# Attention heads packed by DMA into two full chunks ahead of the output projection

**Trace summary.** One profiled execution on the slowest core, in us unless ns is written; L12 is line 12 of the kernel. 1 busy time (PEld: TensorE's weight loads), 2 busy tenths in 40 slices (PEclk: granted clock), 3 DMA queues, 4 the chain that ended last, 5 costly groups with the idle time before them and its releaser, 6 DMA issues.

```text
span 525.9 us, 7726 instructions; the slowest of 8 cores (519.5 to 525.9 us)
## 1 busy us (share of the span) xinstructions
PE 491.0 (93%) x2892; PEld 384.9 (73%) x2892; DVE 355.5 (68%) x731; ACT 200.8 (38%) x366; POOL 190.2 (36%) x219
## 2 busy tenths in 40 slices
PE   7799787998999799999999999999999999999993
PEld 3677563665657454688788888888888888888883
DVE  3569883579974975176768666675766666675776
ACT  4441245655462669433223323232232323232233
POOL 7794012333321432203008855324552355310013
PEclk9999799999999999999999999999999999999998
DMA  7369645002000022200001130111101210000002
GB/s 212 88 139 233 150 91 156 4 5 62 3 2 3 2 63 62 62 1 1 2 1 58 63 121 3 58 62 60 34 29 60 61 60 1 1 1 1 0 1 80
DMA packets 14956, 27.57 MB, mean 52 GB/s; under 512 B 5852, under 2 KB 8552, under 8 KB 14920
## 3 DMA queue, kind: packets, MB, share of 16 engines
q1 hardware_dynamic: 13560, 26.87, 18.7%
q0 software_dynamic: 1152, 0.20, 0.5%
q10 hardware_dynamic: 208, 0.02, 0.0%
HBM read 21.53 MB, written 5.24 MB: 51 GB/s over the span
## 4 chain that ended last, share of the span: by engine, by line
PE 78%; DVE 10%; DMA 4%; ACT 3%; issue 2%; POOL 1%; ACTq 1%; SPq 0%; POOLq 0%; DVEq 0%
PE banks L280 58%; PE banks L1159 10%; PE banks L1261 5%; DVE max L923 3%; PE banks L1163 2%; DMA sums<-attn_raw 2%; ACT probs L1055 1%; PE banks L1134 1%; DMA q_stack<-neg_max 1%; ACT normed L336 1%; DMA x<-in_x 1%; DMA inverse_by_head<-inverse_parts 1%; ACTq L537 0%; DVE xT_lo L744 0%; DVE k_stack L819 0%
## 5 line engine op out<-in xcount | busy, mean ns | idle before, releaser
L280 PE MATMUL banks<-xT_hi,k_stack 128*128 128x512 f32 x544 | 176.7, 396 | 1.0 <-issue 0.8
L280 PEld LDWEIGHTS banks<-xT_hi,k_stack 128*128 128x128 f32 x544 | 102.3, 188 | 24.8 <-issue 1.6
L923 DVE TENSOR_REDUCE max<-banks 128x1 f32<-128x512 f32 (+3 forms) x160 | 93.5, 627 | 28.5 <-PE banks L1163 17.8
L1055 ACT ACTIVATE probs<-banks 128x512 f32<-128x512 f32 (+2 forms) x160 | 82.0, 559 | 78.2 <-PE banks L1163 61.6
L280 PE MATMUL banks<-xT_lo,k_stack 128*128 128x512 f32 x272 | 107.5, 395 | 0.0
L280 PEld LDWEIGHTS banks<-k_stack 128*128 128x128 f32 x816 | 101.9, 190 | 4.3 <-DVE k_stack L844 0.9
L280 PE MATMUL banks<-k_stack 128*128 128x256 f32 x816 | 103.2, 282 | 0.7 <-DVE k_stack L844 0.7
L1079 ACT ACTIVATE probs<-banks 128x512 f32<-128x512 f32 x68 | 40.7, 598 | 162.6 <-PE banks L280 162.5
L838 DVE SCALAR_TENSOR_TENSOR probs<-probs,banks 128x512 f32<-128x512 f32 x68 | 46.7, 687 | 78.5 <-ACT probs L1079 78.4
L695 POOL TENSOR_TENSOR k_stack<-w_stage,one 128x512 fp32r<-128x512 f32 x39 | 45.1, 1155 | 114.2 <-PE banks L280 114.2
L1159 PE MATMUL banks<-q_stack,k_stack 128*128 128x512 f32 (+2 forms) x192 | 64.3, 388 | 5.5 <-DMA q_stack<-neg_max 3.5
(11 more groups left out here) (121 smaller groups left out, 442.1 us busy)
## 6 DMA issues: line engine op xcount, KB each, us to landing
w_stage<-in_w SPq DMA_DIRECT2D x18, 768.0 KB, 5.0
qk_scratch<-qk_hi SPq DMA_DIRECT2D x8, 256.0 KB, 6.1
qk_scratch<-qk_lo SPq DMA_DIRECT2D x8, 256.0 KB, 6.8
q_stack<-qk_scratch SPq DMA_DIRECT2D x12, 128.0 KB, 3.2
k_stack<-qk_scratch SPq DMA_DIRECT2D x6, 256.0 KB, 5.8
out<-x SPq DMA_DIRECT2D x4, 256.0 KB, 2.1
w_stage<-in_place SPq DMA_DIRECT2D x1, 768.0 KB, 10.9
q_stack<-qk_scratch SPq DMA_DIRECT2D x12, 64.0 KB, 3.6
```

The lines of the kernel that those rows point to most:

```text
L280: last = pe.matmul(out, a(c), b(c), start=(c == 0 and n == 0), stop=(c == chunks - 1 and n == 2))
L923: dve.tensor_reduce(m[:, par[0]:par[-1] + 1, pr, i % SUB], heads(step, par, 0, seen(n, i, part)), AX.X, ALU.max).then_inc(s_mx, 1)
L1055: act.activation(pt[:, key % PROBS, 2 * pr + par[0]:2 * pr + par[-1] + 1, 0:w], heads(step, par, wide - w, wide), ACT.Exp, scale=float(DH) ...
```

**Starting point.**

| what | value |
|---|---|
| time, median of 3 (lowest, highest) | 527.24 us (526.42, 543.86) |
| the profiled execution: its time, its span | 527.73 us, 525.9 us |
| TensorE busy | 491.0 us (93%) |
| VectorE busy | 355.5 us (68%) |
| ScalarE busy | 200.8 us (38%) |
| GpSimd busy | 190.2 us (36%) |
| chain that ended last | TensorE 78%, VectorE 10%, DMA 4%, ScalarE 3%, issue 2% |
| HBM traffic | 21.53 MB read, 5.24 MB written |

**Computes.**

```python
def _L0_attn_ref(x, W1, b1, W2, b2):                 # x: 8 x 1024 x 256
    y = jnp.einsum('bse,ef->bsf', x, W1) + b1
    q, k, v = jnp.split(y.reshape(B, S, 16, -1).transpose(0, 2, 1, 3), 3, axis=-1)
    w = jnp.einsum('bhqd,bhkd->bhqk', q, k) / dk     # causal mask, softmax
    ...
    attn = jnp.einsum('bhqk,bhkd->bhqd', w, v).transpose(0, 2, 1, 3).reshape(B, S, E)
    return jnp.einsum('bse,ef->bsf', attn, W2) + b2  # the projection
x = x + _layernorm(_L0_attn_ref(_layernorm(x), L0_attn_W1, L0_attn_b1, L0_attn_W2, L0_attn_b2))
x = x + _layernorm(_L0_ffn_ref(_layernorm(x), ...))  # router, top 8 of 16, experts, shared expert
```

**Patch.** The high and low parts of a half are written to two buffers of their own (the normalized input's, which is no longer needed). For each half, SyncE's queue then issues 8 DMAs (2 parts, 4 heads) that copy each head's 16 rows to its place in two chunks of 128 rows. The projection takes these 2 chunks by three products, 6 in all, and a seventh product of two rows: ones by the two parts of the bias. W2 is loaded without its empty rows. In attention the projection's steps stand 10 units later; in the expert stage two products of the next expert come before the projection, and the steps behind it are in another order.

```diff
-        "norm": ("scale", 2), "scale": ("halves", 2), "halves": ("low", 2), "moments": ("root", 2),
+        "norm": ("scale", 2), "scale": ("halves", 2), "halves": ("low", 2), "low": ("pack", 1), "moments": ("root", 2),
...
-    WAY = [("project", 9), ("project", 12), ("project", 15), ("project", 18), ("moments", 20), ("znorm", 26),
-           ("residual", 33), ("transpose", 49), ("round", 51), ("route", 56), ("tanh", 58),
-           ("by_token", 60), ("choose", 62)]
+    WAY = [("project", 19), ("project", 22), ("project", 25), ("project", 28), ("moments", 30), ("znorm", 36),
+           ("residual", 43), ("transpose", 59), ("round", 61), ("route", 66), ("tanh", 68),
+           ("by_token", 70), ("choose", 72)]
...
-             ("down", 0), *project, ("moments", 1), ("znorm", 1), ("residual", 1), *hidden(2), ("down", 1), *hidden(3),
-             ("transpose", 1), ("round", 1), ("down", 2), ("route", 1), ("tanh", 1), ("down", 3), ("by_token", 1),
+             ("down", 0), *hidden(2), *project, ("moments", 1), ("znorm", 1), ("residual", 1), ("down", 1), *hidden(3),
+             ("down", 2), ("transpose", 1), ("round", 1), ("route", 1), ("tanh", 1), ("down", 3), ("by_token", 1),
              *hidden(4), ("choose", 1)]
...
-        def attn(part, g, t):
-
-            return qk[part][:, g, t * TILE:(t + 1) * TILE] if g < 2 else (xh, xl)[part][:, t, g - 2]
+        def apart_heads(part, g, t):
+
+            return (xh, xl)[part][:, t, g % 2]
+
+        def packed_heads(part, chunk, t):
+
+            return qk[part][:, chunk, t * TILE:(t + 1) * TILE]
...
+                def pack(n):
+
+                    g, qh = HALVES[n]
+                    sp.wait_ge(s_al, n + 1)
+                    after(sp, s_pack, PACKS * n)
+                    for part in range(2):
+                        for hd in range(HG):
+                            to = (g % 2 * HG + hd) * DH
+                            sp.dma_start(packed_heads(part, g // 2, qh)[to:to + DH].bitcast(F32),
+                                         apart_heads(part, g, qh)[hd * SLOT:hd * SLOT + DH].bitcast(F32)
+                                         ).then_inc(s_pack, 16)
+
                 for step in ATTENTION:
                     if step.kind == "part_rows":
                         spread_parts(step.args[0])
+                    if step.kind == "pack":
+                        pack(step.args[0])
...
                 spread_parts(NH - 1)
+                pack(NH - 1)
...
+                            dve.scalar_tensor_tensor(b2[1], b2[0].bitcast(F32), bc[0:2, 6:7], b2s, ALU.mult, ALU.add
+                                                     ).then_inc(s_w2l, 1)
+                            dve.tensor_copy(two_ones, one[0:2].broadcast_to((2, P))).then_inc(s_w2l, 1)
...
-                        act.activation(attn(0, *HALVES[n]), on[:, n % 2], ACT.Copy).then_inc(s_ah, 1)
+                        act.wait_ge(s_v, NBLK // 2)
+                        g, qh = HALVES[n]
+                        if g >= 2:
+                            act.wait_ge(s_pack, PACKS * (HALVES.index((g - 2, qh)) + 1))
+                        act.activation(apart_heads(0, *HALVES[n]), on[:, n % 2], ACT.Copy).then_inc(s_ah, 1)
...
-                            pe.wait_ge(s_al, (FIRST_TILE if t == 0 else NH - 1) + 1)
-                            pe.wait_ge(s_w2l, 2)
+                            pe.wait_ge(s_pack, PACKS * ((FIRST_TILE if t == 0 else NH - 1) + 1))
+                            pe.wait_ge(s_w2l, 4)
...
-                        last = three_products(pe, ps_z(step)[:, s], lambda g: attn(0, g, t)[:, tok],
-                                              lambda g: attn(1, g, t)[:, tok], lambda g: w2[0][:, g],
-                                              lambda g: w2[1][:, g], NG)
-                        last.then_inc(s_z, 1)
+                        three_products(pe, ps_z(step)[:, s], lambda c: packed_heads(0, c, t)[:, tok],
+                                       lambda c: packed_heads(1, c, t)[:, tok], lambda c: w2[0][:, c],
+                                       lambda c: w2[1][:, c], KC, more=True)
+                        pe.matmul(ps_z(step)[:, s], two_ones, b2[1], start=False, stop=True).then_inc(s_z, 1)
```

More of the change, by code:

```diff
@@ L271, in after, with three_products @@
         eng.wait_ge(sem, n)
-def three_products(pe, out, lhs_hi, lhs_lo, rhs_hi, rhs_lo, chunks):
+def three_products(pe, out, lhs_hi, lhs_lo, rhs_hi, rhs_lo, chunks, more=False):
     pairs = [(lhs_hi, rhs_hi), (lhs_hi, rhs_lo), (lhs_lo, rhs_hi)]
@@ L279, in three_products @@
         for n, (a, b) in enumerate(pairs):
-            last = pe.matmul(out, a(c), b(c), start=(c == 0 and n == 0), stop=(c == chunks - 1 and n == 2))
+            last = pe.matmul(out, a(c), b(c), start=(c == 0 and n == 0), stop=(c == chunks - 1 and n == 2 and not more))
     return last
@@ L344, in apply_beside, with build @@
                                ).then_inc(self.done, 1)
-def build(nc, x_in, w1_in, b1c_in, b1v_in, w2_in, gate_in, ebias_in, w_in, ident_in, masks_in,
+def build(nc, x_in, w1_in, b1c_in, b1v_in, w2_in, b2_in, gate_in, ebias_in, w_in, ident_in, masks_in,
           spread_in, place_in, out):
@@ L368, in build @@
         w1s = stage[:, 0].rearrange("p (c n) -> p c n", c=KC)
-        w2s = stage[:, 1, 0:NG * D].rearrange("p (g n) -> p g n", g=NG)
-        gs = stage[:, 1, NG * D:NG * D + KC * NE].rearrange("p (c n) -> p c n", c=KC)
+        w2s = stage[:, 1, 0:KC * D].rearrange("p (g n) -> p g n", g=KC)
+        gs = stage[:, 1, KC * D:KC * (D + NE)].rearrange("p (c n) -> p c n", c=KC)
+        b2s = stage[0:2, 1, NG * D:(NG + 1) * D]
         es_ = [stage[:, i].rearrange("p (a c n) -> p a c n", a=3, c=KC) for i in range(STAGES)]
@@ L374, in build @@
         w1 = [w[:].rearrange("p (c n) -> p c n", c=KC) for w in (w1h, w1l)]
-        w2 = [w[:, 0:NG * D].rearrange("p (g n) -> p g n", g=NG) for w in (w1h, w1l)]
-        wr = [w[:, NG * D:NG * D + KC * NE].rearrange("p (c n) -> p c n", c=KC) for w in (w1h, w1l)]
-        bc = sb("bias_qk", [P, 4 + 2])
+        w2 = [w[:, 0:KC * D].rearrange("p (g n) -> p g n", g=KC) for w in (w1h, w1l)]
+        wr = [w[:, KC * D:KC * (D + NE)].rearrange("p (c n) -> p c n", c=KC) for w in (w1h, w1l)]
+        b2 = [w[0:2, NG * D:(NG + 1) * D] for w in (w1h, w1l)]
+        two_ones = w1h[0:2, (NG + 1) * D:(NG + 1) * D + P]
+        bc = sb("bias_qk", [P, 4 + 3])
         qk = [sb(f"qk_{part}", [P, 2, S], F32R) for part in ("hi", "lo")]
-        def attn(part, g, t):
-            return qk[part][:, g, t * TILE:(t + 1) * TILE] if g < 2 else (xh, xl)[part][:, t, g - 2]
+        def apart_heads(part, g, t):
+            return (xh, xl)[part][:, t, g % 2]
+        def packed_heads(part, chunk, t):
+            return qk[part][:, chunk, t * TILE:(t + 1) * TILE]
         qs = sb("q_stack", [P, NT, H // 2, TILE], F32R)
@@ L476, in build @@
         s_sp, s_an, s_ah, s_al = sem("spread"), sem("attn_normed"), sem("attn_hi"), sem("attn_lo")
+        s_pack = sem("heads_packed")
         s_w2, s_w2h, s_w2l = sem("w2_loaded"), sem("w2_hi"), sem("w2_lo")
@@ L502, in build @@
         FILLS = 6
+        PACKS = 16 * 2 * HG
         STORED = [16 * 2 * QK_FIRST, 16 * 2 * len(QK_ORDER)]
@@ L592, in _ @@
                 sp.dma_start(gs, gate_in).then_inc(s_w2, 16)
+                sp.dma_start(b2s, b2_in).then_inc(s_w2, 16)
                 def load_expert(w):
@@ L615, in _ @@
                         load_expert(0)
-                        sp.wait_ge(s_w2l, 2)
+                        sp.wait_ge(s_w2l, 4)
                         load_expert(1)
@@ L685, in low @@
                     pool.wait_ge(s_ah, n + 1)
-                    pool.tensor_tensor(attn(1, *HALVES[n]), on[:, n % 2], attn(0, *HALVES[n]).bitcast(F32),
+                    pool.tensor_tensor(apart_heads(1, *HALVES[n]), on[:, n % 2], apart_heads(0, *HALVES[n]).bitcast(F32),
                                        ALU.subtract).then_inc(s_al, 1)
@@ L936, in _ @@
                         if n == 2:
-                            dve.wait_ge(s_w2h, 2)
+                            dve.wait_ge(s_w2h, 3)
                             dve.tensor_tensor(w2[1], w2s, w2[0].bitcast(F32), ALU.subtract).then_inc(s_w2l, 1)
                             dve.tensor_tensor(wr[1], gs, wr[0].bitcast(F32), ALU.subtract).then_inc(s_w2l, 1)
+                            dve.scalar_tensor_tensor(b2[1], b2[0].bitcast(F32), bc[0:2, 6:7], b2s, ALU.mult, ALU.add
+                                                     ).then_inc(s_w2l, 1)
+                            dve.tensor_copy(two_ones, one[0:2].broadcast_to((2, P))).then_inc(s_w2l, 1)
                         rows = 2 * PAIRS * SUB
@@ L1062, in _ @@
                     if step.kind == "maxima" and step.args[0] == 1:
-                        act.wait_ge(s_w2, 32)
+                        act.wait_ge(s_w2, 48)
                         act.wait_ge(s_v, NBLK // 2)
@@ L1066, in _ @@
```

(9 more changed lines are left out.)

**Outcome.** New time over old: 1.0321, so slower.

| what | before | after |
|---|---|---|
| time, median | 528.06 us (526.42 to 543.86, 4 runs) | 544.97 us (542.59 to 547.17, 4 runs) |
| ratio to before, 95% interval | | 1.0321 (1.0293 to 1.0350): slower |
| the profiled execution: its time, its span | 527.73, 525.9 us | 544.65, 542.7 us |
| TensorE busy | 491.0 us (93%) | 500.0 us (92%) |
| TensorE instructions (matmul) | 2892 | 2852 |

What follows compares the result with a forecast made beforehand. TensorE was taken to bound the kernel in the second half's projection; about 4 us gained by fewer products and smaller W2, about 4 us paid to queue and order, gave 526.5 us, range 521.5 to 531 us.

Steps and rivals of the forecast that it cites:

- the price of about 4 us: SyncE's queue and expert stage: packs delay inverse transfers (0.9 us and 2 us), uncovered rounding costs 1 us.
- two places where a pack delays an inverse transfer: SyncE's queue: last but one half's pack delays inverse transfers 0.9 us; in attention, after 120.45, 2 us of stall.
- A term put at nothing: Projection: packs land before their projections, which were moved later, so no wait was priced.
- The saved products: TensorE, 40 fewer products, 4.8 us: 20 in the dense stretch gain 2.4 us, 20 inside attention, at half, 1.2 us.
- The order, priced at 1 us: Expert stage: down projection no longer stands between transposes and router product, leaving the rounding between them uncovered, 1 us.
- The uncovered rounding: Expert stage, between the transposes and the router product: no down projection covers it any more, 1 us.
- The slow way: Every pack but the last delays the next inverse sums 7 times 3.58 us: near 548 us; over 2% slower: 0.04.

**Why the prediction was wrong.**

Forecast was no change, 526.5 us: 4 us gained by fewer products, 4 us paid to SyncE's queue and to the order. Measured was 3.2% slower, 16.9 us.

The main cause: the 64 pack DMAs (8 for each half, that is for 4 heads and 512 queries) stood in SyncE's queue ahead of the transfers of the next half's inverse softmax sums, or landed too late, and TensorE waited for them and then ran at about half its clock. Without the 64 DMAs and the waits on them the kernel took 528.9 us (ratio 1.0020 to before, against 1.0321). With all of them, but three packs issued behind the next half's inverse transfers, it took 533.5 us (1.0106): 11.3 us of the loss was the place of three packs in the queue. Without the fifth half's pack and its wait as well, 528.6 us (1.0018): the other 4.6 us was the first projection's wait for its pack, with the slow products behind it. The order took 4.6 us more, and the saved products gave back 2 to 3.5 us.

Point by point:

- The step that failed: the price of about 4 us. Of it, 2.9 us was for two places where a pack delays an inverse transfer, and issuing these two packs and the third half's behind the inverse transfers won back 11.3 us. The places were right: the packs of the second and of the last but one half. The forecast counted only the waits, too short, and left out the lower clock behind them.
    - The wait. Eight issues took 4.98 us, and the forecast took 3.58 us from another transfer's row. The stalls were 3.44 us instead of 2, and 1.83 us instead of 0.9. By itself this would be an error of some 2 us.
    - The clock. After these two waits, and the one for the first projection's pack, TensorE worked at 0.52 to 0.58 of its clock for 4 to 6 us each, which for three waits is 7.4 us of full-speed work. With products of no use put in front of the three waits the clock stayed at 1.00 there, and the kernel took 540.7 us (1.0264), about 3 us less, at the edge of the noise; one part came back as a wait of 2.21 us for the next half's inverse, with the lower clock behind it. The Trainium skill, "TensorE: Matmul & The Clock Gate", section "HAM oscillation — how this bites in real kernels", describes the same: a wait for a DMA lets TensorE's clock fall to half, so that the next work starts slow. This trace agrees, with 0.52 in the 6 us behind a wait of 3.44 us.
- A term put at nothing: the packs were said to land before their projections. This was false for the first projection. The low part of its half was done at 164.94 us, its pack was issued from 164.97 to 169.95 us, and the product came at 171.60 after 3.09 us of standing still. That wait and the slow products behind it cost 4.6 us. The prediction had not set the 10 units by which the projection was moved against the low part, the issue and the landing together.
- The saved products, counted at 4.8 us of TensorE and about 4 us of gain with the smaller W2. With the fewer products and no pack DMAs, in the old order, the kernel took 524.8 us (0.9960 of before), 2.1 us less. The forecast gave the new seventh product of a block the 0.119 us of the others. Of two rows, it took about 0.48 us, as much as four of them, so that a block of 128 tokens became 0.2 to 0.3 us shorter and not 0.6. What the smaller W2 gave was not measured apart.
- The order, priced at 1 us, cost 4.6 us by itself: with only the order changed, the kernel before took 533.1 us (1.0087). The uncovered rounding was foreseen, but as 1 us; its wait grew from 1.0 to 2.7 us, and the clock fell behind it. A wait of 2.7 us for VectorE, which had the first tokens' residual ahead of the maxima, was not foreseen. How the 4.6 us divide between the two was not tested.
- The slow way, every pack but the last delaying an inverse by its whole issue time, was named at 548 us. That it came near to the 545 us measured is chance: two inverse transfers were waited for and one pack was late, and the clock and the order made up the rest.

The Trainium skill, "DMA: Bandwidth & Descriptors", section "Issuing engines are not separate DMA queues", has the time to initiate a DMA as usually small beside the DMA itself. Here the measurement differs and decides: one issue took 0.62 us, near a third of the 2.0 us from a pack DMA's issue to its landing (median, page of the profile), and the 8 issues of a pack took 4.98 us.

Not measured: packing the four heads of a half by 2 DMAs in place of 8. A run of this gave no time, so whether the queue would be held for a shorter time, or an issue grow with the rows that it describes, is open.

**What to carry to other kernels.**

Before adding small transfers to a queue, write down which transfer of that queue the bound engine waits for next, and issue the urgent one first: here the same 64 DMAs cost 3.0% in one order, and 0.9% with three packs moved behind the transfers that TensorE was waiting for. Price a wait of a busy TensorE with the slow stretch behind it, and a moved step by a run or a trace of its own: here the order alone took 4.6 us, more than the saved products gave. Do not count a product by the price of its neighbours when its shape differs: one product of two rows took as long as four of 128 rows.

**What the runs showed of the hardware.**

- The issue of a 32 KB DMA within SBUF (16 rows of 2 KB) kept SyncE's queue for 0.62 us, against 0.45 us for one of the larger ones from HBM scratch to the stacks (8 in 3.58 us).
- A product of two rows (2x256) among products of 128 rows took about 0.48 us of TensorE's time, against 0.119 us for each of the others. Why was not tested.
- Behind a wait of 1.83 us (2.24 us for the weight load ahead of it) the granted clock was 0.58 over the next 4 us. A wait of 2.71 to 2.73 us for the router's input was followed by the lower clock on all eight cores where the order alone was changed (on the slowest, 24 products of 256 columns in 4.41 us), but on one of eight in the changed kernel. Its slowest core:

```profile
274.88 0.40 PE L280 MATMUL banks<-xT_hi,w_hi 128*16 128x512 f32 x1 [2.71 <-DVE xT_lo L836]
...
276.28 3.03 PE L280 MATMUL banks<-k_stack 128*128 128x256 f32 x24
```

There the same 24 products took 3.03 us, so the length of a wait alone does not tell whether the clock falls.
